# Three of a pair's 52 exponentials on VectorE, and a prologue in one block, in a narrow-head attention

### What does this kernel compute?

```python
    x = x + jnp.tanh(g_xattn[0]) * _L0_xattn_ref(ctx_1024, mask_BxS2_bf1, _layernorm(x, axis=-1), ...)
    x = x + jnp.tanh(g_ffn[0]) * _L0_ffn_ref(_layernorm(x, axis=-1), ...)
    x = x + jnp.tanh(g_xattn[1]) * _L1_xattn_ref(_layernorm(x, axis=-1), ctx_1024, ctx_1024, ...)
    x = x + jnp.tanh(g_ffn[1]) * _L1_ffn_ref(_layernorm(x, axis=-1), ...)

    def _L1_xattn_ref(Q, K, V, Wq, bq, Wk, bk, Wv, bv, Wo, bo):
        q = _split_heads(Q @ Wq + bq)          # 16 heads of 16
        k = _split_heads(K @ Wk + bk)
        v = _split_heads(V @ Wv + bv)
        scores = jnp.einsum('bhqd,bhkd->bhqk', q, k) / np.sqrt(D_K)
        probs = jax.nn.softmax(scores, axis=-1)
        attn = jnp.einsum('bhqk,bhkd->bhqd', probs, v)
        out = attn.transpose(0, 2, 1, 3).reshape(B, S, D_MODEL)
        return out @ Wo + bo
```

### Which lines change?

VectorE takes three of a pair's 52 exponentials: both steps of tile 3 (steps 6 and 7) and the first step of tile 18 (step 36). It scales and copies the scores out of PSUM, rounds, and evaluates a polynomial. Tile 3 is applied after tile 15, the half of tile 18 after tile 25. The first head's turn moves from behind tile 14 to behind tile 17. The prologue is one block: the context and weights are loaded during the layer before, keys are projected beside the statistics, ScalarE writes the high part straight from PSUM, VectorE the low part, and GpSimd clears V. The branch tests for the loop without maxima first.

```diff
-        lora_ffn(nc, m, d["l0f_w1"], d["l0f_b1"], d["l0f_w2"], d["l0f_b2"], d["l0f_scale"])
+            ci = ContextInputs(nc, m, early, [d[n] for n in ("ctxT", "l1x_wq", "l1x_wk", "l1x_wv", "l1x_bqk", "l1x_bv")])
+            lora_ffn(nc, m, d["l0f_w1"], d["l0f_b1"], d["l0f_w2"], d["l0f_b2"], d["l0f_scale"], ci.load)
...
-                layernorm_transposed(nc, m, "c_ln", m.X, xT, 0, 4, loads=loads)
+                    @block.gpsimd
+                    def _(pool):
+                        pool.wait_ge(ci.loaded, ci.LOADED)
+                        nc.gpsimd.tensor_scalar(w[:, 0], w[:, 0], SCALE, None, ALU.mult).then_inc(wq_scaled, 1)
+                        nc.gpsimd.memset(head_ones[:], 0.0).then_inc(v_cleared, 1)
+                        nc.gpsimd.memset(V[:], 0.0).then_inc(v_cleared, 1)
+                    @block.tensor
+                        project(range(0, NK - 2))
+                        turn_group(0)
+                        project(range(NK - 2, NK))
+                        turn_group(1)
+                        for g in range(4):
+                            project(range(NK + 2 * g, NK + 2 * g + 2))
+                            if g + 2 < 4:
+                                turn_group(g + 2)
+                        for v in range(NV):
+                            if v == LENGTHS_AT:
+                                lengths()
+                            values(v)
+                    @block.vector
+                        statistics()
+                        low(range(0, 3))
+                        stage(0)
+                        low(range(3, NK - 2))
+                        stage(1)
+                        low(range(NK - 2, NK))
+                        stage(2)
+                        low(range(NK, NK + 2))
+                        stage(3)
+                        low(range(NK + 2, NU))
...
+            DVE_TILE, DVE_HALF = 3, (CT + 5, 0)
+            DVE_STEPS = (2 * DVE_TILE, 2 * DVE_TILE + 1, 2 * DVE_HALF[0] + DVE_HALF[1])
+            TILE_AT, HALF_AT, TURN_FIRST_AT = CT + 2, TILES - 1, CT + 4
...
-                                pe.wait_ge(exped, i * (2 * TILES) + EXPED_FOR.get(n, n - 2))
+                                owner = BANK_FROM.get(n, n - 3)
+                                back = 1 if n < 3 else 0
+                                if owner in DVE_STEPS:
+                                    pe.wait_ge(taken, i * N_DVE + (DVE_STEPS.index(owner) + 1 - back * N_DVE))
+                                else:
+                                    pe.wait_ge(exped, i * N_ACT + (acted_to(owner) + 1 - back * N_ACT))
...
-                            apply(t)
+                            if t != DVE_TILE:
+                                apply(t, tuple(hp for hp in range(2) if (t, hp) != DVE_HALF))
+                            if t == TILE_AT:
+                                apply(DVE_TILE, (0, 1))
+                            if t == HALF_AT:
+                                apply(DVE_HALF[0], (DVE_HALF[1],))
-                            if t == CT + 1:
+                            if t == TURN_FIRST_AT:
                                 turn(0, i * 2)
-                    with pe.If(bits > SAFE_BITS):
+                    with pe.If(bits <= SAFE_BITS):
...
+                        def exponentials(steps, at):
+                            w = len(steps) * 2 * BANK
+                            x, whole, out = exp_in[:, 0:w], exp_whole[:, 0:w], dve_probs[:, 0:w]
+                            for k, n in enumerate(steps):
+                                dve.wait_ge(scored, i * (2 * TILES) + (n + 1))
+                                nc.vector.tensor_scalar(exp_in[:, k * 2 * BANK:(k + 1) * 2 * BANK],
+                                                        m.PS[:, STEP_BANKS[n]:STEP_BANKS[n] + 2, :].rearrange("p b c -> p (b c)"),
+                                                        EXP_LOG2E, EXP_LEAST, ALU.mult, ALU.max).then_inc(taken, 1)
+                            nc.vector.tensor_scalar(whole, x, EXP_MAGIC, -EXP_MAGIC, ALU.add, ALU.add).then_inc(exp_step, 1)
+                            nc.vector.tensor_tensor(x, x, whole, ALU.subtract).then_inc(exp_step, 1)
+                            nc.vector.tensor_scalar(whole.bitcast(int32), whole, 127.0, float(2 ** 23), ALU.add,
+                                                    ALU.mult).then_inc(exp_step, 1)
+                            nc.vector.tensor_scalar(out, x, EXP_TERMS[5], None, ALU.mult).then_inc(exp_step, 1)
+                            for j, k in enumerate((4, 3, 2, 1)):
+                                nc.vector.scalar_tensor_tensor(out=out, in0=out, scalar=EXP_TERMS[k], in1=x, op0=ALU.add,
+                                                               op1=ALU.mult).then_inc(exp_step, 1)
+                            nc.vector.scalar_tensor_tensor(out=out, in0=out, scalar=EXP_TERMS[0], in1=whole, op0=ALU.add,
+                                                           op1=ALU.mult).then_inc(dve_exped, 1)
                         place_values(0)
                         if not first:
-                            output(1, i * 2 - 1)
+                            output(1, i * 2 - 1, i * N_EVENTS)
                         place_values(1)
-                        output(0, i * 2)
+                        exponentials(DVE_STEPS[0:2], 0)
+                        output(0, i * 2, i * N_EVENTS + HEAD_END[0])
+                        exponentials(DVE_STEPS[2:3], 1)
```

More of the change, by code:

```diff
@@ L1502, in _, with __init__, load, narrow_attention @@
                                                    op0=ALU.mult, op1=ALU.add).then_inc(added, 1)
-def narrow_attention(nc, m, rows_d, ctxT_d, wq_d, wk_d, wv_d, wo_d, bqk_d, bv_d, bo_d, q_parts, k_parts, pw):
+class ContextInputs:
+    def __init__(self, nc, m, own, sources):
+        sb = lambda n, s: own.enter_context(nc.sbuf_tensor(f"c_{n}", s, fp32))
+        self.sources = sources
+        self.cT, self.w = sb("cT", [P, DK * CTX]), sb("wqkv", [P, 3, DK, D])
+        self.bqk, self.bv = sb("bqk", [P, 2, 2]), sb("bv", [P, D])
+        self.loaded = m.sem("c_loaded")
+        self.LOADED = 6 * 16
+    def load(self, sp):
+        ctxT_d, wq_d, wk_d, wv_d, bqk_d, bv_d = self.sources
+        sp.dma_start(self.cT[:].rearrange("p (k n) -> p k n", k=DK), ctxT_d).then_inc(self.loaded, 16)
+        for i, w_d in enumerate((wq_d, wk_d, wv_d)):
+            sp.dma_start(self.w[:, i], w_d).then_inc(self.loaded, 16)
+        sp.dma_start(self.bqk[:], bqk_d).then_inc(self.loaded, 16)
+        sp.dma_start(self.bv[:], bv_d.partition_broadcast(P)).then_inc(self.loaded, 16)
+def narrow_attention(nc, m, ci, rows_d, wo_d, bo_d, q_parts, k_parts, pw):
     SCALE = CH_D ** -0.5
@@ L1543, in narrow_attention @@
                 sp_ = lambda n, s, d=fp32: proj.enter_context(nc.sbuf_tensor(f"c_{n}", s, d))
[L1544 to L1547, removed]
+                cT, w, bqk, bv = ci.cT[:].rearrange("p (k n) -> p k n", k=DK), ci.w, ci.bqk, ci.bv
                 hi = [sp_("qh", [P, 2, S], fp16), sp_("kh", [P, 2, CTX], fp16)]
                 lo = [sp_("ql", [P, 2, S], fp16), sp_("kl", [P, 2, CTX], fp16)]
[L1550 to L1563, removed]
-                layernorm_transposed(nc, m, "c_ln", m.X, xT, 0, 4, loads=loads)
[L1566 to L1572, removed]
                 squares = [sp_("q_squares", [P, 2, S], bf16), sp_("k_squares", [P, 2, CTX], bf16)]
@@ L1576, in narrow_attention @@
                 peaks, top = sp_("peaks", [P, 2]), sp_("top", [1, 2])
-                squared, normed, peaked, peaks_turned, topped = (
-                    m.sem(f"c_{n}") for n in ("squared", "lengths", "peaked", "peaks_turned", "topped"))
-                ones_set = m.sem("c_ones_set")
+                stats, work = sp_("stats", [P, ST, 6]), sp_("work", [P, 8, ST])
+                staged = [sp_(f"staged{i}", [P, 4, D]) for i in range(2)]
+                kept_q, kept_k, out_in = m.sem("c_kept_q"), m.sem("c_kept_k"), m.sem("c_out_in")
+                projected, acted, squared, low_done = (m.sem(f"c_{n}") for n in ("projected", "acted", "squared", "low"))
+                v_projected, v_taken = m.sem("c_v_projected"), m.sem("c_v_taken")
+                normed, peaked, peaks_turned, topped = (
+                    m.sem(f"c_{n}") for n in ("lengths", "peaked", "peaks_turned", "topped"))
+                ones_set, v_cleared, wq_scaled, bq_scaled = (
+                    m.sem(f"c_{n}") for n in ("ones_set", "v_cleared", "wq_scaled", "bq_scaled"))
+                stats_done, ln_step, root_wanted, root_done = (
+                    m.sem(f"c_{n}") for n in ("stats", "ln_step", "root_wanted", "root_done"))
+                staged_done, x_turned, x_moved = (m.sem(f"c_{n}") for n in ("staged", "x_turned", "x_moved"))
+                K_UNITS = [(1, j, c0, min(BANK, CTX - c0)) for j in range(2) for c0 in range(0, CTX, BANK)]
+                Q_UNITS = [(0, j, c0, BANK) for c0 in range(0, S, BANK) for j in range(2)]
```

(172 more changed lines are left out.)

99 lines of the change are left out of this document (65 added, 34 removed).

### Where does the old version spend its time?

How to read it: one execution, slowest core, us unless ns; L and a number is a source line. 1 busy time by engine, 2 the same in 40 slices (tenths; PEclk the granted TensorE clock), 3 DMA queues, 4 the chain that set the end, 5 groups by cost and what they waited for, 6 DMA issues and landing times. The chain is left out here.

```text
span 3140.3 us, 71631 instructions
## 1 busy us (share of the span) xinstructions
PE 2917.2 (93%) x29570; PEld 1453.8 (46%) x29570; DVE 2243.9 (71%) x2829; ACT 1942.9 (62%) x2643; POOL 511.4 (16%) x569
## 2 busy tenths in 40 slices
PE   5999999999999999999999797899996997989979
PEld 3444444444444444444445455222223766556755
DVE  6888888888889888888878876100006886768866
ACT  5665656656656656566556523799994766247742
POOL 0000000000001000000000010200002773347710
PEclk8999999999999999999999888999998999999999
DMA  2000000000000000000000002211101000100000
GB/s 80 8 2 7 4 2 9 2 5 5 2 7 4 2 7 3 2 4 2 2 2 2 32 1 82 69 28 28 34 22 52 11 11 20 41 14 18 5 1 27
DMA packets 30101, 51.69 MB, mean 16 GB/s; under 512 B 6135, under 2 KB 22602, under 8 KB 28618
## 3 DMA queue, kind: packets, MB, share of 16 engines
q1 hardware_dynamic: 29770, 46.91, 4.8%
HBM read 41.04 MB, written 5.83 MB: 15 GB/s over the span
## 5 line engine op out<-in xcount | busy, mean ns | idle before, releaser
L771 ACT ACTIVATE a_probs<-PS 128x1024 f32<-128x1024 f32 x928 | 950.1, 1025 | 570.7 <-PE PS L524 564.0
L537 PE MATMUL PS<-a_probs,a_V 64*64 64x512 f32 x7424 | 981.2, 590 | 5.7 <-DVE a_heads_outT L958 4.6
L1018 DVE TENSOR_TENSOR a_prob_sums<-a_prob_sums,a_probs 128x1024 f32<-128x1024 f32 x512 | 628.6, 1228 | 109.8 <-ACT a_probs L771 84.6
L1015 DVE SCALAR_TENSOR_TENSOR a_prob_sums<-a_probs,a_valid,a_prob_sums 128x1024 f32<-128x1024 f32 x384 | 508.7, 1325 | 74.0 <-ACT a_probs L771 60.4
L524 PE MATMUL PS<-a_Q_hi,a_K_hi 64*64 64x512 f16 x3712 | 386.4, 381 | 5.6 <-ACT a_probs L771 4.9
L1836 ACT ACTIVATE c_probs<-PS 128x1024 f32<-128x1024 f32 (+1 forms) x416 | 382.6, 1082 | 8.7 <-PE PS L1755 7.1
L524 PE MATMUL PS<-a_Q_hi,a_K_lo 64*64 64x512 f16 x3712 | 383.5, 378 | 2.3 <-issue 2.3
L524 PE MATMUL PS<-a_Q_lo,a_K_hi 64*64 64x512 f16 x3712 | 383.2, 377 | 0.0
L537 PEld LDWEIGHTS PS<-a_probs,a_V 64*64 64x64 f32 x7424 | 290.1, 133 | 167.5 <-issue 22.5
L67 POOL CAST a_heads_hi<-a_heads_outT 128x512 f16<-128x512 f32 x31 | 49.6, 1601 | 1443.7 <-DVE a_heads_outT L974 1443.7
L524 PEld LDWEIGHTS PS<-a_Q_hi,a_K_hi 64*64 64x64 f16 x3712 | 118.7, 106 | 262.3 <-issue 257.5
(11 more groups left out here) (352 smaller groups left out, 4501.1 us busy)
## 6 DMA issues: line engine op xcount, KB each, us to landing
c_Qop<-q_part SPq DMA_DIRECT2D x96, 64.0 KB, 2.3
c_Kop<-k_part SPq DMA_DIRECT2D x96, 50.0 KB, 2.0
d_raw<-in_l1f_w_dram SPq DMA_DIRECT2D x18, 256.0 KB, 3.2
d_tables<-in_rotary_dram SPq DMA_DIRECT2D x2, 2048.0 KB, 10.8
X<-in_x_dram SPq DMA_DIRECT2D x2, 1024.0 KB, 9.8
out_dram<-X SPq DMA_DIRECT2D x8, 256.0 KB, 2.1
c_cT<-in_ctxT_dram SPq DMA_DIRECT2D x1, 1601.0 KB, 6.4
a_probs<-in_ctx_dram SPq DMA_DIRECT2D x3, 512.0 KB, 5.3
```

What stands on the lines that cost most here:

```text
L537: last = nc.tensor.matmul(m.PS[64 * h:64 * h + 64, PVB + g, :], V[e][rows, s, 64 * h:64 * h + 64], probs[n % 4][rows, h * BANK:(h + 1) * B ...
L771: nc.scalar.activation(probs[n % 4][:], m.PS[:, b0:b0 + 2, :].rearrange("p b c -> p (b c)"), ACT.Exp).then_inc(exped, 1)
L1015: nc.vector.scalar_tensor_tensor(out=sums, in0=new, scalar=valid[:, s:s + 1], in1=sums, op0=ALU.mult, op1=ALU.add).then_inc(summed, 1)
L1018: nc.vector.tensor_tensor(sums, sums, new, ALU.add).then_inc(summed, 1)
```

### How fast was the old version?

| | us |
|---|---|
| median of 3 runs | 3140.16 |
| profiled execution, its own time | 3142.05 |
| its span | 3140.3 |
| TensorE (PE) busy, share of the span | 2917.2 (93%) |
| VectorE (DVE) busy | 2243.9 (71%) |
| ScalarE (ACT) busy | 1942.9 (62%) |
| stretch 2126 to 2222 (two pairs of the loop): PE / DVE / ACT busy of 96 | 89.53 / 7.84 / 95.79 |
| stretch 1920 to 1940 (prologue): PE / DVE / ACT busy of 20 | 12.97 / 12.93 / 8.77 |

### Did it help?

The edit cost 0.64% of the run time.

The kernel after takes 3161.47 us, the median of 6 runs (3156.55 to 3163.39), against 3140.8 for the kernel before, the median of 6: ratio 1.0064, 95% interval 1.0051 to 1.0077. It is 0.6% slower. The profiled execution has a span of 3159.8 us against 3140.3.

The account below looks back on a forecast made before the run. ScalarE's exponentials were taken to set the loop's pace, with TensorE following through three score buffers. From 3140 us, 23 lost in the loop less 15 gained before it gave 3148; predicted 3147 us, range 3120 to 3163.

Parts of the forecast that it names:

- The mechanism: In the attention loop, a step handed to VectorE keeps its score buffer until read; scores issue in order, so ScalarE waits.
- both waits: At steps 6 and 7, ScalarE runs dry after steps 5 and 8: about 2.9 us idle against 1.84 saved.
- The direction: Whole kernel: slower at chance 0.47, faster 0.31, within 0.2% 0.22.
- About 15 us: Gain before the loop: 12 us from an earlier last query part, 2 or 3 more from values, lengths and the branch.
- "2 or 3" us: Prologue: further gain from values, lengths and the branch, whose jump partly moves to the loop's end.
- the loop's loss: Narrow attention's loop: 1 us lost in seven pairs at steps 6 and 7, 2 in all eight at step 36; 23 us.
- The net of 8 us: Whole kernel: 23 us lost in the loop less 15 gained before it, from 3140 to 3148 us.
- The two waits it named: ScalarE idle in a pair: 2.9 us around steps 6 and 7, and 2.9 us at step 36 against 0.92 saved.
- The first pair: At steps 6 and 7 of the loop's first pair, the change about breaks even.
- The case that the prediction priced at 3121 us: VectorE gets to its steps within ScalarE's slack; the loop breaks even or gains 5 us; faster had chance 0.31.
- what they were priced at: VectorE's reads of 1024 scores in the loop: about 1.2 us each, priced by the reduction over 1024.
- narrowly: VectorE's polynomials in the loop should be ready when applied, but only narrowly.

### Why the kernel became slower, and where the prediction held

**The main cause.** The three exponentials a pair that moved to VectorE made ScalarE, which sets the loop's pace, wait for longer than the steps had cost it. With all of them back on ScalarE and the new prologue kept, the kernel took 3124.07 us against 3161.47, and its loop 383.0 us between first and last exponential, as in the kernel before (383.1), against 421.0. The 24 steps saved 24 x 0.92 = 22 us; ScalarE's idle time in the loop, 55 us where it had been under 2, and restarts that no longer overlap the exponential ahead of them took it back, and 38 us more.

**The mechanism: forecast, and it held at the half, but at the tile only for the smaller of two waits.** The prediction said that a step given to VectorE keeps one of three score buffers until VectorE has read it, while scores are issued in order. In the trace after, the read of step 36, the first half of tile 18, starts at 2154.71, behind a turn (2153.27) and a division (2154.37); the next score waits 2.06 us for it and the next exponential 1.92. Taking the half step from tile 20 instead, where VectorE is free, shortened the loop from 421.0 to 400.4 us. Leaving out the polynomial, with the reads where they were, left it at 419.7. So at the half it is when the scores are read that costs, and at neither place how long VectorE computes on them.

At steps 6 and 7, the two of tile 3, the prediction put both waits down to VectorE's reads. Only the second, 0.54 us, ended with a score that had waited for a read. The first, 1.85 us, ended with TensorE's apply of tile 2: its probability buffer is the one that the next exponential needs, and ScalarE comes to it two steps sooner when it skips tile 3. The prediction counted the score buffers and not these. How much of the 1.85 a read at once would leave, the first pair and a run with tile 5 show below: 1.58 and 1.57.

**The direction and the prologue held, the latter with a size a little off.** About 15 us were forecast from the prologue and the branch; from the first statistics to the first scores it became 18.6 us shorter, of which 2.5 come back at the loop's end. With the loop undone and the rest kept, the kernel was 16.6 us below the kernel before. The branch was the part that was undervalued at "2 or 3" us together with values and lengths: in the trace before TensorE's first score stood 8.0 us behind the end of the bound (1981.32), and in the trace after 0.8 us (1959.73). At the loop's end the reverse shows, but smaller: the turning of the attended rows started 0.7 us after the start of the last head's division before, and 3.2 us after it now. The two traces fit a jump that moved to the end and became cheaper; no run changed the branch alone. These are rows of the kernel before, VectorE's bound and last multiplication by the inverse, and TensorE's work behind it:

```profile
1973.19 0.15 DVE L1686 TENSOR_TENSOR c_bound<-c_top 1x1 f32<-1x1 f32 x1
...
2369.04 0.42 DVE L1861 TENSOR_TENSOR c_attended<-PS,c_inverse 128x256 f32<-128x256 f32 x1
...
2369.78 5.20 PE L1471 MATMUL PS<-ident,c_attended 128*128 128x128 f32 x32 [1.07 <-PEq L1709]
```

and of the kernel after at the loop's end:

```profile
2386.34 0.43 DVE L2070 TENSOR_TENSOR c_attended<-PS,c_inverse 128x256 f32<-128x256 f32 x1
...
2389.57 5.15 PE L1475 MATMUL PS<-ident,c_attended 128*128 128x128 f32 x32 [3.56 <-PEq L1866]
```

**The term that was mis-sized: the loop's loss.** The prediction put 23 us on it, 3 us for a pair; it was 37.9. The net of 8 us became 21, and the time lay only 1.5 us below the upper end of the range of 3120 to 3163. The two waits it named were smaller than forecast: 1.85 + 0.54 = 2.4 us for steps 6 and 7 where it said 2.9, and 1.92 for step 36 where it said 2.9. It left out four other terms:

- 0.70 us at the border between two pairs, where the late half apply (1.03 us) stands ahead of the next pair's third score. With the half back on ScalarE this wait was gone.
- 0.51 + 0.27 us behind tile 15 in every pair. The whole late tile (1.04 us) is applied there on top of that tile's own apply, and ScalarE, which skips step 36, asks for TensorE's next score a step sooner. With the half back on ScalarE, or taken from tile 20, the late apply stayed where it is and only the 0.27 was left, so the 0.51 needs both.
- about 0.7 to 1.5 us after a wait of TensorE, because its clock fell: eight times in seven of the eight pairs, four behind the read of step 36 and four behind those of tile 3. Behind the 2.06 us in which it did nothing the granted clock was 0.77, 0.50 and 0.88 in successive windows of 2 us; 0.50 is the lower of its levels, 1.2 of 2.4 GHz, and a two-step score took 1.04 us there against 0.60. In the other four pairs the clock stayed at 1.00 behind the same wait. The Trainium skill, "TensorE: Matmul & The Clock Gate", section "HAM oscillation — how this bites in real kernels", describes waits for DMA between matmuls that send the clock back to half rate. The trace shows such a fall behind waits for VectorE, but not behind each of them.
- about 6 us in all for the restarts. An exponential behind a gap takes 1.02 us, while one in an unbroken row adds about 0.92. This is an estimate from the sum: idle time in the loop grew from 1.6 to 55.2 us, by 53.6, which less 22.1 saved leaves 31.5 of the 37.9; the other 6.4 over 58 restarts are 0.11 each.

**The first pair** was forecast to break even at steps 6 and 7, as it has no earlier head to divide, and it about did: ScalarE idled 1.58 us there, against 1.84 saved. (The 0.80 just ahead of it is not the tile's: the trace before has 0.8 us there, and the run with all exponentials on ScalarE 0.82.) VectorE had been idle for 5.08 us until these scores came:

```profile
1965.90 2.58 DVE L2041 TENSOR_SCALAR c_exp_in<-PS 128x1024 f32<-128x1024 f32 x2 [5.08 <-PE PS L1917]
...
1968.55 2.86 ACT L2019 ACTIVATE c_cT<-PS 128x1024 f32<-128x1024 f32 x3 [1.58 <-PE PS L1946]
```

So most of the tile's wait is not VectorE's lateness. Tile 5 in place of tile 3, read as soon as scored and without the half, shows the same: ScalarE still idles 1.57 us, until TensorE has applied the tile ahead of the skipped one, and 0.27 later on, together exactly two steps. The kernel then takes as long as with all steps on ScalarE (ratios to the kernel before 0.9953 and 0.995). The case that the prediction priced at 3121 us, VectorE always within ScalarE's slack and the loop breaking even, is thus the one that this placement reaches, 3126 us when scaled to the kernel before at 3140.65.

The Trainium skill, "Perfetto Trace Analysis", section "Optimization Strategy", says that a gap that repeats on the engine that should be saturated can mean too few buffers for the next tile. The 1.57 us, the same in every pair of the run with tile 5, agree with it; no run added a buffer.

What stays open: the first statistics came 3.0 us earlier in the trace after. The layer before differs only in the loads added to it, and the five further kernels, alike up to there, have their first exponential anywhere from 1956.0 to 1961.9, so this is within what traces of the same code differ by.

### What carries over to other kernels?

Work taken from the engine that sets the pace is worth its time only if the helper also gives back the buffers as fast: count when the helper gets to its read, behind what else stands in its program, and how many steps the slack covers, before counting the steps saved. Count every buffer that the faster engine then comes to sooner, its outputs as well as the scores. Place the handed-over step where the helper is idle; here two tiles' difference was worth 20.6 us of a loop of 421, and the better of two placements of a tile only broke even, since its buffers and the late apply cost what it saved. A wait put on TensorE can cost more than its length, as the matmuls behind it sometimes run at the lower clock: here in four of eight pairs behind the same wait of 2.06 us.

### What was not expected of the hardware?

The reads cost what they were priced at, and the polynomial was ready with time to spare and not narrowly: tile 3's ended 4.3 us before its apply (2144.9 against 2149.2). A pass with one source from SBUF took 1.23 us for 2048 elements, while one from PSUM took 1.22 us for 1024 and one with two sources 2.29 us for 2048, and the tile's polynomial took 17.6 us (2127.3 to 2144.9). The Trainium skill, "VectorE: DVE Perf Modes", section "The perf-mode tier table (the rule you actually need)", gives fp32 passes with one source in SBUF twice the rate of those with two, and not those that read PSUM; these rows agree:

```profile
2127.32 1.23 DVE L2045 TENSOR_SCALAR c_exp_whole<-c_exp_in 128x2048 f32<-128x2048 f32 x1
...
2128.58 2.29 DVE L2047 TENSOR_TENSOR c_exp_in<-c_exp_in,c_exp_whole 128x2048 f32<-128x2048 f32 x1
```

In the first pair the same pass took 1.62 us, while GpSimd was at work on the next layer's weights.
